# A four-layer macaron network on one core: order of the expert weight loads, and of the routing weights, in the two large mixtures

### What does this kernel compute?

```python
def _moe_block(x2d, wg_router, w_gate, w_up, w_down, ws_gate, ws_up, ws_down):
    scores = softmax(x2d @ wg_router.T)
    topk_w, topk_idx = top_k(scores, 6)
    topk_w = topk_w / (sum(topk_w) + 1e-20)
    # each token goes to its 6 experts, up to a capacity C = 384 rows of an expert
    xe = rows of x2d, by expert
    g, u = xe @ w_gate[e], xe @ w_up[e]
    ye = (silu(g) * u) @ w_down[e]
    y = sum over the 6 chosen experts of topk_w * ye[their rows]
    sh = silu(x2d @ ws_gate) * (x2d @ ws_up) @ ws_down
    return y + sh
x = x + 0.5 * moe(layernorm(x))     # stage 0
x = x + retention(layernorm(x))     # stage 1
x = x + 0.5 * moe(layernorm(x))     # stage 2, same weights
# nine more stages follow
```

### What does the change do?

In the order of all engines, the last four pieces of the first half's combination weights move behind the second activation of shared expert 33 and behind the split of experts 0 and 1. In SyncE's program, the load of expert 6 moves from behind the store of expert 2 to behind the load of expert 3. Every other load from 4 on comes ahead of the store of results of its iteration; from expert 7 on it is also issued one iteration earlier, into the slot of the expert whose down projection has just ended (before: of the one ahead of that).

```diff
             todo.append(("up", 33, 1) if si == 0 else ("slots", si))
             weigh_steps(todo, si, 0, 17, 20)
             todo.append(("slots", si) if si == 0 else ("up", 33, 1))
-            weigh_steps(todo, si, 0, 20, 24)
             todo.append(("swiglu", 33, 1))
             todo.append(("split",))
+            weigh_steps(todo, si, 0, 20, 24)
             todo.append(("down", 33))
             todo.append(("overflow",))
...
                     sp.wait_ge(PE, "down", si, s[1], 3)
                     sp_expert(sp, si, s[1] - 30)
+                    if s[1] == 33:
+                        sp.wait_ge(V, "wk", si, 0)
+                        sp_expert(sp, si, 6)
                 elif s[0] == "out":
                     e = s[1]
+                    n = e + 5 if e >= 2 else e + 4
+                    if n < 32:
+                        sp.wait_ge(PE, "out", si, e)
+                        sp_expert(sp, si, n)
                     sp.wait_ge(V if e % 2 else A, "y", si, e)
                     if si:
                         sp.wait_ge(V, "X", si - 2, NT - 1)
                     rows = ye[e * CAP:e * CAP + MAIN, :].rearrange("(j p) d -> p j d", p=128)
                     sp.dma(rows, M0.yo[e % 2]).then_inc(s_ye[e % 2], "out", si, e, by=16)
-                    n = e + 4
-                    if n < 32:
-                        if n == 6:
-                            sp.wait_ge(V, "wk", si, 0)
-                        else:
-                            sp.wait_ge(PE, "out", si, n - 4 if n < 6 else n - 5)
-                        sp_expert(sp, si, n)
```

### Where does the old version spend its time?

The page is one execution under the profiler, slowest core; times in us unless marked ns, Lnnn a source line. Parts: engine busy times, 40 slices in busy tenths (PEclk is TensorE's granted clock), DMA queues, the critical chain, the costliest instruction groups (busy, mean ns, idle before and its releaser), DMA issues. The chain is left out here.

```text
span 2100.8 us, 30205 instructions
## 1 busy us (share of the span) xinstructions
PE 1737.8 (83%) x11138; PEld 1424.4 (68%) x11138; DVE 1469.9 (70%) x3097; ACT 1228.6 (58%) x2445; POOL 899.0 (43%) x872
## 2 busy tenths in 40 slices
PE   6778668988777266789789999889989998998799
PEld 4677636866777135577568887567777676776688
DVE  7866668657766575777577666677778678776665
ACT  3465446653666126822862443788888878878443
POOL 0555352003554630030362210157878777778411
PEclk9999879989999567979899999899999999999799
DMA  8376421412666310000002010000000100000111
GB/s 302 119 214 208 148 80 37 162 38 69 210 202 195 97 59 1 1 1 1 0 1 90 13 49 1 16 11 26 21 21 21 31 16 21 26 14 1 43 44 33
DMA packets 74320, 138.63 MB, mean 66 GB/s; under 512 B 11444, under 2 KB 52532, under 8 KB 73140
## 3 DMA queue, kind: packets, MB, share of 16 engines
q1 hardware_dynamic: 63412, 107.23, 15.2%
q0 software_dynamic: 10752, 29.37, 5.6%
HBM read 112.45 MB, written 24.12 MB: 65 GB/s over the span
## 5 line engine op out<-in xcount | busy, mean ns | idle before, releaser
L79 PE MATMUL ps<-work_r 128*128 128x256 f32 (+2 forms) x1392 | 301.4, 310 | 74.4 <-DVE work_r L91 63.1
L79 PE MATMUL ps<-H_r,wt_r 128*128 128x512 f32 (+1 forms) x732 | 289.8, 436 | 10.7 <-DVE wt_r L91 7.7
L79 PEld LDWEIGHTS ps<-work_r 128*128 128x128 f32 (+1 forms) x1392 | 232.2, 197 | 91.5 <-DVE work_r L91 73.2
L79 PE MATMUL ps<-wt,work 128*128 128x256 f32 (+2 forms) x1144 | 237.4, 383 | 16.9 <-POOL work L91 6.9
L91 DVE TENSOR_TENSOR work<-work,ps 128x512 f32<-128x512 f32 (+4 forms) x314 | 177.6, 566 | 93.4 <-ACT work L87 59.0
L87 ACT ACTIVATE work<-ps 128x512 f32<-128x512 f32 (+3 forms) x355 | 167.6, 495 | 121.4 <-PE ps L79 103.5
L79 PEld LDWEIGHTS ps<-wt,work 128*128 128x128 f32 (+1 forms) x1144 | 179.3, 209 | 43.8 <-ACT work L87 10.3
L99 DVE SCALAR_TENSOR_TENSOR wt<-ps,wt 128x511 f32<-128x511 f32 (+2 forms) x234 | 174.5, 748 | 35.6 <-ACT wt L87 30.0
L79 PE MATMUL ps<-ering_r,work_r 128*128 128x256 f32 (+1 forms) x806 | 194.4, 308 | 1.0 <-ACT work L87 1.0
L91 POOL TENSOR_TENSOR work<-work 128x256 f32<-128x256 f32 (+2 forms) x164 | 139.1, 850 | 115.7 <-ACT work L87 87.4
L145 POOL DMA_INDIRECT work<-Hd,work x128 | 123.6, 965 | 151.8 <-DVE ering L91 121.2
(11 more groups left out here) (224 smaller groups left out, 4195.0 us busy)
## 6 DMA issues: line engine op xcount, KB each, us to landing
ering<-in_moe_w SPq DMA_DIRECT2D x85, 624.0 KB, 5.8
ye<-work SPq DMA_DIRECT2D x64, 256.0 KB, 3.0
wt<-in_ssd_wg SPq DMA_DIRECT2D x64, 128.0 KB, 2.2
ye<-early SPq DMA_DIRECT2D x1, 4096.0 KB, 14.6
wt<-in_ssd_wg SPq DMA_DIRECT2D x8, 512.0 KB, 3.6
Hd<-H SPq DMA_DIRECT2D x16, 128.0 KB, 1.9
wt<-in_ret_fc SPq DMA_DIRECT2D x2, 1024.0 KB, 12.1
work<-Hd,work POOLq DMA_INDIRECT x128, 3.8
```

What stands on the lines that cost most here:

```text
L79: self.last = self.e.matmul(o, l, r, start=start, stop=stop, skip_group_check=True)
```

### How long did it take before?

| | us |
|---|---|
| device time, median of 3 runs (2100.32 to 2105.52) | 2103.41 |
| profiled execution, its device time | 2102.58 |
| its span in the profile | 2100.8 |
| TensorE matmuls busy | 1737.8 (83%) |
| VectorE busy | 1469.9 (70%) |
| ScalarE busy | 1228.6 (58%) |
| GpSimd busy | 899.0 (43%) |

### What happened to the run time?

Change in run time: -4.2%.

| | before | after |
|---|---|---|
| device time, median, us | 2102.76 (8 runs) | 2014.35 (8 runs, 2010.89 to 2019.41) |
| span of the profiled execution | 2100.8 | 2010.9 |
| TensorE matmuls busy | 1737.8 | 1718.2 |
| loop of routed experts, first mixture (first store issued to last) | 167.3 | 126.9 |
| the same, second mixture | 168.2 | 126.9 |

The ratio is 0.958, 95% interval 0.9566 to 0.9594: the kernel became 88 us faster.

The account below looks back on a forecast made before the run. Rounds of routed experts were taken to be bound by the arrival of weights. Wait 63, less contention 15, plus clock 5 and routing weights 2, gave 55 us off 2103.4: 2048 us, range 2026 to 2076.

Parts of the forecast that it names:

- what contention keeps: Routed-expert loops: slower landing, with GpSimd's and ScalarE's own work, keeps 15 of TensorE's 63.1 us wait; rounds of about 4.4 us.
- what the clock gives back: TensorE in the routed-expert loops: fewer pauses mean less time at a reduced granted clock, returning perhaps 5 us.
- what the later routing weights give: Ahead of the routed-expert loops: the second shared half passes VectorE earlier, ahead of work needed anyway; an estimated 2 us.
- The wait that goes: Routed-expert loops of both mixtures: earlier loads remove TensorE's idle time behind VectorE's split, 63 us before the contention allowance.
- The estimate of 3.8 us for a round at full share: Routed-expert rounds: moving one round's 1.16 MB would take 3.8 us at full DMA share, against 5.6 us at 0.68.
- The strongest way to the other side: Routed-expert rounds: stores queue behind loads, freeing buffers late; 0.3 us more in 60 rounds, 2121 us; slower by over 0.3%: 0.02.

### Why was the prediction wrong in size?

The prediction was 2048 us with 2026 to 2076 as its range; 2014.35 us was measured. The direction and the mechanism held, and three terms of the sum were mis-sized, all to the same side: what contention keeps, what the clock gives back, and what the later routing weights give.

**The main cause.** In both loops of routed experts, ScalarE and behind it VectorE and TensorE waited for experts' weights, 77.0 us in all on ScalarE, with the long waits in every second round: in one of the longest, the load was issued 2.85 us ahead of the moment at which ScalarE was ready for it and took 6.6 us to land. The change issues it 9.5 us ahead, and the wait is gone: the two loops went from 167.3 and 168.2 us to 126.9 and 126.9, which is 81.7 of the 89.9 us of span. With SyncE's new order alone, the routing weights put back, the loops took the same 126.9 us each and the kernel 2024.9 us. Two kernels with only a part of the additional lead show that it is a matter of lead against landing: with the load again behind the store but one expert earlier it took 2017.4 us, with the old expert number but ahead of the eviction 2019.0 us. The kernel before took 2100.4 us in the same series. Each part alone covers nearly the whole landing.

**The wait that goes: 63 us, right.** The page before put 63.1 us of TensorE's idle time behind VectorE's split of the weights, and 77.0 us of ScalarE's behind the loads. They fell to 3.3 and 0 us, and TensorE's whole idle time in the loops fell by 60.7 us. I had said that the lead grows from about one round to about two; it was 2.85 us, 0.7 of a round of 4.0 us, and became 9.5 us, 2.4 rounds.

**Contention keeps 15 us: wrong, at most 3.3 stayed.** I expected rounds of 4.4 us, held up by slower transfers and by the work of GpSimd and ScalarE. Of the 63.1 us of wait 3.3 are left, 1.0 of them in the loops. The first half of the step was real: with each load issued 0.42 us behind a store as before, but for an expert one higher, the DMA engines' share rose from 0.70 to 0.90 and the loads landed in 6.8 instead of 6.0 us. The second half failed: a longer landing costs nothing as long as the lead covers it. In the changed kernel the engines moved 292 GB/s at a share of 0.93, the loads landed in 6.0 us, and the lead was 9.5. The estimate of 3.8 us for a round at full share fits (0.93 of 4.0 us is 3.7), and TensorE's own 4.0 us was longer, so TensorE set the round. What I had not done is to take TensorE's time for a round without a pause from the trace of the kernel before. It stood there, between the transposes that open two rounds, with no idle time between them:

```profile
205.27 0.60 PE L83 MATMUL ps<-cst,work 128*128 128x128 f32 x4
...
209.25 0.60 PE L83 MATMUL ps<-cst,work 128*128 128x128 f32 x4
```

The strongest way to the other side was that stores would wait behind 624 KB of weights and free their buffers too late. The first half of it is real: in the kernel before with only load and store exchanged, so that the load is issued directly ahead of the store, the store landed in 5.1 us instead of 3.1. The buffer is needed two rounds later, and no engine waited for it.

**Clock returns 5 us: wrong, it returned about 17, and TensorE's busy time fell by 20.9.** Behind a pause of 3.66 us the mean granted clock was 0.53 for 5.5 us, so mostly the lower of the two levels, 1.2 GHz. I had read this one stretch and no sum over all of them. The mean clock of the whole loops held the sum: 0.94 over 167 us and 0.96 over 168 us are 0.06 x 167 + 0.04 x 168 = 17 us lost. After the change it is 1.00 in both loops, and the same matmuls are busy for 243.2 instead of 264.2 us. What the other 4 us of busy time are, the runs do not show; in the two kernels with only a part of the additional lead, the clock was 1.00 in both loops too, and the same matmuls were busy for 246.9 and 247.0 us. With load and store exchanged, which left about half of the wait (30.0 of 63.1 us), the clock from 120 to 180 us was 0.97, against 0.94 before; where the wait was nearly gone, 1.00. The Trainium skill, page "TensorE: Matmul & The Clock Gate", section "What's actually happening", says that the gate opens and closes by how busy TensorE has recently been; the trace agrees, as the clock was 0.94 and 0.96 in the loops with pauses and 1.00 without them.

**The later routing weights give 2 us: wrong, they gave 9 to 11.** Moving those pieces of VectorE's work alone took the kernel from 2101.0 to 2092.0 us; taken out of the changed kernel it cost 11 us. The stretch ahead of the loop became 4.0 and 6.3 us shorter. I priced it as a small estimate without reading the one row that it acts on: TensorE stood 4.31 us ahead of expert 33's down projection, and the 32 matmuls behind that pause took 10.16 us, against 7.17 us without it. Here too the pause cost clock besides: 3.0 us, at a granted clock of 0.70.

**The sum.** 60.7 us of idle time and 20.9 us of busy time in the loops, 10.9 ahead of them, 1.5 elsewhere (the remainder), less 4.1 us by which this profiled execution was later at its beginning: 89.9 us of span. The device times say 88.

**The loads' place in the queue** was in no term. With only load and store exchanged, the weights landed in 4.6 instead of 6.0 us, and the kernel took 2060.0 us: that step alone, without an earlier expert, is worth 40 us. In the change as made it can add little, since the lead of 9.5 us is longer than either landing: with the load behind the store again, but one expert earlier, the ratio to the kernel before was 0.9602 instead of 0.958, about 5 us, and the two intervals overlap.

### What carries over to other kernels?

Where a pipeline waits for prefetched data, compare two numbers from the timeline: the time from issue to first use without the wait, and the time to landing. Once the lead is above the landing, the engine that is next sets the round, so take that engine's time for one round from an undisturbed round of the same trace, and do not take off an allowance for contention that no row shows: contention lengthens the landing, and costs only what the lead does not cover. Add the clock that pauses cost TensorE, from the mean granted clock of the whole stretch. Put a transfer that something waits for ahead of one that has slack.

### What did the runs show of the hardware?

- Of two transfers issued within half a microsecond on SyncE's queue, the first one gains: 624 KB landed in 6.0 us behind a 256 KB store and in 4.6 ahead of it, the store in 3.1 and in 5.1. The Trainium skill, page "DMA: Bandwidth & Descriptors", section "Two DMAs through the same engine are not ordered", says that in one queue of one DMA engine descriptors start in order but are pipelined, so that when a later one completes, an earlier one has finished reading but perhaps not writing. The trace agrees with the order of the starts, as what goes first lands sooner; whether both are under way together, these landing times do not show.
- A fuller DMA lengthens landing: 624 KB, issued 0.42 us behind a 256 KB store, landed in 6.0 us at a share of the DMA engines of 0.70 (213 GB/s) and in 6.8 at 0.90 (287 GB/s). At a share of 0.93 (293 GB/s), but 1.4 to 2.1 us behind the store, it landed in 6.0.
- A pause of TensorE can cost clock besides its own length: a pause of 4.31 us was followed by 3.0 us more for 32 matmuls, at a granted clock of 0.70 instead of 1.00.
